# A graph attention kernel: every gather takes 127 rows, and the last row of each tile is fetched by register

### What does this kernel compute?

```python
h = maximum(layernorm(x), 0)
for l in range(2):                      # N = 12500, E = 200000, D = 64, H = 4, DH = 16
    Q, K, V = h @ wq, h @ wk, h @ wv    # per head: [N, H, DH]
    Eh = edge_attr @ we
    s = sum(K[src] * Q[dst] * Eh, -1) / sqrt(DH)
    score = exp(clip(s, -5, 5))
    wV = segment_sum(V[src] * score, dst)
    Z = segment_sum(score, dst)
    h1 = layer_norm(h + (wV / (Z + 1e-6)) @ wo + bo, g1, be1)
    h = layer_norm(h1 + relu(h1 @ w1 + b1) @ w2 + b2, g2, be2)
out = x + h
```

### What does the change do?

The partition range of each gather goes from 128 to 127, on the side of the indices and of the destination. SyncE fetches row 127 of each of the eight tiles of every group into the same `kv` slot, with eight one-row DMAs, and no whole tiles; `sp_kv` is gone, and VectorE waits for two semaphores per group instead of one. GpSimd makes all of a layer's 1563 calls. SyncE's and VectorE's loops are no longer unrolled by four passes, as the pattern now repeats with each pass.

```diff
@@ -74,11 +74,7 @@
 LAST_TILES = -(-E // P) - (GROUPS - 1) * TILES
 assert 0 < LAST_TILES <= TILES
 IDX_AHEAD = RING
-TILE_EVERY = 8
-SP_TILES = GROUPS // TILE_EVERY
-SP_ROWS = P // TILE_EVERY
-QUADS = ITERS // 4
-assert ITERS == 4 * QUADS + 1 and SP_TILES == 2 * QUADS and TILE_EVERY == 2 * RING
+POOL_ROWS = P - 1
 PIECES = ((0, 3), (3, 6), (6, 8))
 
 
@@ -114,8 +110,7 @@
         rel = sb("rel", [P, GROUPS + 2, TILES])
         carry_rel = sb("carry_rel", [P, GROUPS + 1])
 
-        sp_all = sb("sp_all", [1, SP_TILES * P], I32)
-        sp_kv = sb("sp_kv", [P, 2, 2 * D])
+        sp_all = sb("sp_all", [1, EDGE_TILES], I32)
         src_slot = sb("src_slot", [P, RING, TILES], I32)
         kv = sb("kv", [P, RING, TILES, 2 * D])
         attr = sb("attr", [2 * D, RING, GE // 2])
@@ -228,7 +223,7 @@
         indices_loaded = sem("indices_loaded")
         attr_loaded = [sem(f"attr_loaded{s}") for s in range(RING)]
         q_win_loaded = [sem(f"q_win_loaded{s}") for s in range(2)]
-        sp_kv_fetched = [sem(f"sp_kv_fetched{k}") for k in range(2)]
+        kv_row_fetched = [sem(f"kv_row_fetched{s}") for s in range(RING)]
         kv_gathered = [sem(f"kv_gathered{s}") for s in range(RING)]
         q_pad_zeroed = sem("q_pad_zeroed")
         sums_zeroed = [sem(f"sums_zeroed{l}") for l in range(L)]
@@ -371,43 +366,22 @@
             def attr_group(g):
                 return edge_attr_t[bass.ds(g, 1)].rearrange("a h f e -> (a h f) e")
 
-            def fetch_rows(l, t, j, s, first_quad, last_quad):
-
-                ahead = 4 * j + s + 1
-                tile, part = divmod(ahead, TILE_EVERY)
-                parts = (0, part) if first_quad and ahead == 1 else (part,)
-                if last_quad and tile == 2:
-                    return
-                k = 2 * t + tile
-                if part == 0 and (tile == 2 or not first_quad):
-                    sp.wait_ge(msg_ready, done(l * GROUPS + TILE_EVERY * (k - 2) + TILE_EVERY - 1))
-                    sp.sem_inc(sp_passed, 1)
-                for c in parts:
-                    _, rows = nc.values_load_multi_w_load_instructions(
-                        sp_all[0:1, bass.ds(k * P + c * SP_ROWS, SP_ROWS)],
-                        engines=[mybir.EngineType.SP], min_val=0, max_val=NP_ - 1,
-                        skip_runtime_bounds_check_because="an edge's source is a node, so below N")
-                    for r, row in enumerate(rows):
-                        p = c * SP_ROWS + r
-                        sp.dma_start(sp_kv[p:p + 1, tile % 2, :], kv_table[l][bass.ds(row, 1), :])\
-                            .then_inc(sp_kv_fetched[tile % 2], 16)
-
-            def load_pass(l, t, j, first_quad=False, last_quad=False, fetch=True):
-
-                i = 4 * t + j
-                _, firsts = nc.values_load_multi_w_load_instructions(
-                    base_all[0:1, bass.ds(RING * i, RING)], engines=[mybir.EngineType.SP], min_val=0, max_val=NP_ - 1,
-                    skip_runtime_bounds_check_because="a group's first target is a node, so below N")
-                for s in range(RING):
-                    n = l * GROUPS + 4 * i + s
-                    sp.wait_ge(edge_projected, done(n - RING))
-                    sp.dma_start(attr[:, s, :], attr_group(4 * i + s)).then_inc(attr_loaded[s], 16)
-                    sp.wait_ge(query_spread, done(n - 2))
-                    sp.dma_start(q_win[:, s % 2, :], q_table[l][bass.ds(firsts[s], WIN), :]).then_inc(q_win_loaded[s % 2], 16)
-                    if s == 0 and not (first_quad and j < LAG):
-                        load_nsum(l, i - LAG, l * GROUPS + 4 * i - 2)
-                    if fetch:
-                        fetch_rows(l, t, j, s, first_quad, last_quad)
+            def load_group(l, i, s):
+
+                n = l * GROUPS + 4 * i + s
+                sp.wait_ge(edge_projected, done(n - RING))
+                sp.dma_start(attr[:, s, :], attr_group(4 * i + s)).then_inc(attr_loaded[s], 16)
+                first = sp.value_load(base_all[0:1, bass.ds(4 * i + s, 1)], min_val=0, max_val=NP_ - 1)
+                sp.wait_ge(query_spread, done(n - 2))
+                sp.dma_start(q_win[:, s % 2, :], q_table[l][bass.ds(first, WIN), :]).then_inc(q_win_loaded[s % 2], 16)
+                sp.wait_ge(msg_ready, done(n - RING))
+                sp.sem_inc(sp_passed, 1)
+                _, rows = nc.values_load_multi_w_load_instructions(
+                    sp_all[0:1, bass.ds((4 * i + s) * TILES, TILES)], engines=[mybir.EngineType.SP], min_val=0,
+                    max_val=NP_ - 1, skip_runtime_bounds_check_because="an edge's source is a node, so below N")
+                for t, row in enumerate(rows):
+                    sp.dma_start(kv[POOL_ROWS:P, s, t, :], kv_table[l][bass.ds(row, 1), :])\
+                        .then_inc(kv_row_fetched[s], 16)
 
             def load_nsum(l, j, written, w=PAIR):
                 if written is not None:
@@ -429,16 +403,16 @@
             with sp.If(bad < 1):
                 for l in range(L):
                     wait_tables(l)
-                    for j in range(4):
-                        load_pass(l, 0, j, first_quad=True)
-                        if j == 0:
+                    for i in range(LAG):
+                        for s in range(RING):
+                            load_group(l, i, s)
+                        if i == 0:
                             zero_sums(l)
-                    with sp.Fori(1, QUADS - 1) as t:
-                        for j in range(4):
-                            load_pass(l, t, j)
-                    for j in range(4):
-                        load_pass(l, QUADS - 1, j, last_quad=True)
-                    load_pass(l, QUADS, 0, fetch=False)
+                    with sp.Fori(LAG, ITERS) as i:
+                        for s in range(RING):
+                            load_group(l, i, s)
+                            if s == 0:
+                                load_nsum(l, i - LAG, l * GROUPS + 4 * i - 2)
                     load_nsum(l, LAST, (l + 1) * GROUPS, QUAD)
             with sp.Else():
                 for l in range(L):
@@ -487,14 +461,13 @@
                         pool.sem_inc(pool_passed, 1)
                         for t in range(tiles):
                             nc.gpsimd.indirect_dma_start(
-                                out=kv[:, s, t, :], out_offset=None, in_=kv_table[l][:, :],
-                                in_offset=bass.IndirectOffsetOnAxis(ap=src_slot[:, s, t:t + 1], axis=0),
+                                out=kv[0:POOL_ROWS, s, t, :], out_offset=None, in_=kv_table[l][:, :],
+                                in_offset=bass.IndirectOffsetOnAxis(ap=src_slot[0:POOL_ROWS, s, t:t + 1], axis=0),
                             ).then_inc(kv_gathered[s], 16)
 
                     with pool.Fori(0, (ITERS - 1) // GATHER_PASSES) as trip:
                         for k in range(GATHER_PASSES * RING):
-                            gather_group(l * GROUPS + GATHER_PASSES * RING * trip + k, k % RING,
-                                         TILES - int(k % TILE_EVERY == TILE_EVERY - 1))
+                            gather_group(l * GROUPS + GATHER_PASSES * RING * trip + k, k % RING)
                     for s in range(RING - 1):
                         gather_group((l + 1) * GROUPS - RING + s, s)
 
@@ -1083,21 +1056,13 @@
                 v.tensor_scalar(carry_onehot[:, s % RING, :], iota_ps[0:WIN], carry_rel[0:WIN, bass.ds(g, 1)], None,
                                 ALU.is_equal).then_inc(carry_onehot_built, 1)
 
-            def use_keys(l, t, j, s, n, last_pass):
-
-                by_sp = j % 2 == 1 and s == RING - 1
-                tail = s == RING - 1
-                a_quad = 4 * TILES - 2 * int(tail)
-                a_layer = QUADS * a_quad + (LAST_TILES if tail else TILES)
-                so_far = TILES * (j + 1) - ((j + 1) // 2 + (TILES - LAST_TILES) * int(last_pass)) * int(tail)
-                mine = TILES - int(by_sp)
-                dve.wait_ge(kv_gathered[s], 16 * (l * a_layer + so_far) + 16 * a_quad * t)
+            def use_keys(l, i, s, n, last_pass):
+
+                lacking = (TILES - LAST_TILES) * (l + int(last_pass)) if s == RING - 1 else 0
+                dve.wait_ge(kv_row_fetched[s], 16 * TILES * (l * ITERS + i + 1))
+                dve.wait_ge(kv_gathered[s], 16 * (TILES * (l * ITERS + i + 1) - lacking))
                 dve.wait_ge(edge_projected, done(n))
-                last = v.tensor_tensor(prod[:, 0:mine], kv[:, s, 0:mine, 0:D], e_bank[:, 0:mine], ALU.mult)
-                if by_sp:
-                    dve.wait_ge(sp_kv_fetched[j // 2], 16 * P * (l * QUADS + t + 1))
-                    last = v.tensor_tensor(prod[:, mine], sp_kv[:, j // 2, 0:D], e_bank[:, mine], ALU.mult)
-                last.then_inc(key_used, 1)
+                v.tensor_tensor(prod[:], kv[:, s, :, 0:D], e_bank[:], ALU.mult).then_inc(key_used, 1)
 
             def use_queries(n):
```

(37 more changed lines are left out.)

### What does the profiler show before the change?

One profiled execution on the slowest core, in us unless ns is written; L12 is line 12 of the kernel. 1 busy time (PEld: TensorE's weight loads), 2 busy tenths in 40 slices (PEclk: granted clock), 3 DMA queues, 4 the chain that ended last, 5 costly groups with the idle time before them and its releaser, 6 DMA issues.

```text
span 4049.7 us, 95344 instructions
## 1 busy us (share of the span) xinstructions
PE 3071.8 (76%) x21419; PEld 2910.4 (72%) x21419; DVE 2462.7 (61%) x8678; ACT 1025.3 (25%) x2034; POOL 2935.7 (72%) x3091
## 2 busy tenths in 40 slices
PE   5687878787787778877848777777877778777776
PEld 3677777776777777777838777776777777777775
DVE  6466566666656566666635665656666666656666
ACT  4222222222222222222212222222222222222222
POOL 2777777777777777777647777777777777777774
PEclk8677777777777767677657676667666676666766
DMA  5333333333333333333223333333333333333331
GB/s 169 119 93 90 92 94 90 92 90 94 90 92 89 94 90 91 92 92 92 81 89 89 91 87 87 88 90 88 87 88 89 88 87 88 88 90 88 87 88 54
DMA packets 333269, 369.97 MB, mean 91 GB/s; under 512 B 193890, under 2 KB 231907, under 8 KB 332739
## 3 DMA queue, kind: packets, MB, share of 16 engines
q0 software_dynamic: 98496, 201.92, 18.8%
q1 hardware_dynamic: 163204, 143.21, 12.4%
q10 hardware_dynamic: 71168, 21.41, 2.2%
HBM read 328.18 MB, written 38.04 MB: 90 GB/s over the span
## 4 chain that ended last, share of the span: by engine, by line
POOL 69%; issue 23%; SPq 2%; PE 2%; DVE 2%; DMA 1%; POOLq 1%; ACT 0%; ACTq 0%; DVEq 0%
POOL kv L489 69%; SPq L392 1%; DMA sums<-zeros 0%; PE acc_bank L619 0%; PE q_bank L609 0%; POOLq L487 0%; SPq L386 0%; POOLq L485 0%; DMA q_table<-kv 0%; PE e_bank L600 0%; DMA q_table<-zeros 0%; DMA kv<-kv_table,src_slot 0%; PE e_bank L638 0%; DMA nsum<-sums 0%; PE hid_bank L561 0%
## 5 line engine op out<-in xcount | busy, mean ns | idle before, releaser
L489 POOL DMA_INDIRECT kv<-kv_table,src_slot x3078 | 2931.9, 953 | 1067.2 <-issue 1066.3
L600 PE MATMUL e_bank<-we_sb,attr 128*128 128x128 f32 x3136 | 735.0, 409 | 864.5 <-DVE prod L1096 483.9
L600 PEld LDWEIGHTS e_bank<-we_sb,attr 128*128 128x128 f32 x3136 | 635.6, 300 | 917.0 <-issue 485.1
L609 PE MATMUL q_bank<-q_win,onehot_t 80*128 80x64 f32 x6272 | 977.0, 322 | 0.0
L609 PEld LDWEIGHTS q_bank<-q_win,onehot_t 80*128 80x128 f32 x6272 | 936.9, 236 | 52.6 <-issue 52.6
L1096 DVE TENSOR_TENSOR prod<-kv,e_bank 128x512 f32<-128x512 f32 (+1 forms) x392 | 266.2, 679 | 1069.3 <-DMA kv<-kv_table,src_slot 1048.7
L619 PE MATMUL acc_bank<-msg,onehot_f 128*80 128x68 f32 x6272 | 790.0, 308 | 36.1 <-ACT onehot_f L773 36.0
L619 PEld LDWEIGHTS acc_bank<-msg,onehot_f 128*80 128x80 f32 x6272 | 763.2, 223 | 36.8 <-ACT onehot_f L773 36.8
L762 ACT CAST onehot_t<-t_bank 80x1024 f32<-80x1024 bf16 x393 | 396.2, 1008 | 526.1 <-PE t_bank L593 508.5
L773 ACT CAST onehot_f<-onehot 128x640 f32<-128x640 bf16 x392 | 284.1, 725 | 468.6 <-issue 398.5
L767 ACT ACTIVATE msg<-clip 128x32 f32<-128x32 f32 x392 | 89.9, 229 | 1136.5 <-DVE clip L1115 1102.9
(11 more groups left out here) (125 smaller groups left out, 2240.0 us busy)
## 6 DMA issues: line engine op xcount, KB each, us to landing
attr<-in_edge_attr_t SPq DMA_DIRECT2D x392, 256.0 KB
sp_kv<-kv_table SPq DMA_DIRECT2D x6144, 0.5 KB
kv<-kv_table,src_slot POOLq DMA_INDIRECT x3078
sums<-carry ACTq DMA_DIRECT2D x392, 21.2 KB
q_win<-q_table SPq DMA_DIRECT2D x392, 20.0 KB
sums<-zeros SPq DMA_DIRECT2D x8, 850.0 KB, 6.9
nsum<-sums SPq DMA_DIRECT2D x94, 68.0 KB
kv_table<-kvq ACTq DMA_DIRECT2D x47, 128.0 KB
```

What stands on the lines that cost most here:

```text
L489: nc.gpsimd.indirect_dma_start(out=kv[:, s, t, :], out_offset=None, in_=kv_table[l][:, :], in_offset=bass.IndirectOffsetOnAxis(ap=src_slot ...
L600: last = pe.matmul(e_bank[:, t::TILES // 2, :], attr[:, s, t * P:(t + 1) * P], we_sb[:, l, :], start=True, stop=True)
L609: last = pe.matmul(q_bank[:, t, :], onehot_t[:, s % 2, t, :], q_win[:, s % 2, :], start=True, stop=True)
```

### How long did it take before?

| | before |
|---|---|
| time, median of 3 runs | 4046.05 us (4043.48 to 4049.9) |
| profiled execution | 4051.53 us, span 4049.7 us |
| granted TensorE clock, mean | 0.695 |
| GpSimd (POOL) busy | 2935.7 us (72%), 3091 instructions |
| TensorE (PE) busy | 3071.8 us (76%) |
| VectorE (DVE) busy | 2462.7 us (61%) |
| ScalarE (ACT) busy | 1025.3 us (25%) |
| gather queue q0 | 98496 packets, 201.92 MB, 18.8% of 16 engines |
| SyncE's queue q1 | 163204 packets, 143.21 MB, 12.4% |

### What was predicted before the run?

GpSimd's gather calls were taken to bound the kernel: 4046 us before, + 60 for 48 more calls, - 8 for one row less per call, gave 4098 us, range 3600 to 4170.

### Did it help?

| | before | after |
|---|---|---|
| time, median | 4045.04 us (4043.48 to 4049.9, 4 runs) | 11033.82 us (11031.16 to 11039.12, 4 runs) |
| profiled execution, span | 4049.7 us | 11031.0 us |
| gathers | 3078 | 3126 |
| busy of one gather on GpSimd, mean | 0.953 us | 2.549 us |
| GpSimd idle before gathers | 1067.2 us | 3009.8 us |

The account below looks back on a forecast made before the run.

Parts of the forecast that it names:

- theory R: GpSimd's pauses belong to a store of about 1024 entries per engine: some 190 expected at 61 rows; no chance given.
- GpSimd bounds the kernel and its calls set the pace: Whole kernel before: 3078 calls start 1.25 us apart, 3850 us, without waiting for another engine; VectorE follows.
- 48 more calls at 1.25 us are +60 us: GpSimd's path: whole tiles taken back from SyncE make 3126 calls instead of 3078, +60 us.
- One row less takes some 8 us off in all: GpSimd's gathers: 23 us off if all busy time went with rows; about a third taken, 8 us.
- cheaper path: GpSimd's gathers: an uneven gather built 15% cheaper in busy time gives 3670 us; faster had chance 0.43.
- dearer path: GpSimd's gathers: an uneven gather may cost more; called possible, no size given; slower had chance 0.53.
- SyncE's one-row fetches, 228 ns each and sent ahead, are free: SyncE: eight fetches per group take under 2 us of its 10 us, about two groups ahead.
- The ring of four groups hides a later landing: Gathered rows: on fewer engines a gather lands later than 4.0 us, which the four-group ring should hide.

### Why was the prediction wrong?

The forecast was 4098 us, between 3600 and 4170; the kernel took 11033.82 us. It had the direction and missed the size by 6.9 ms.

**The main cause.** A gather of 127 rows keeps GpSimd busy 2.549 us, one of 128 rows 0.953 us, and GpSimd's gathers are what the whole kernel waits for. Over all calls the busy time grew by 7969.6 - 2931.9 = 5037.7 us, 72 in 100 of the growth of the span (6981.3 us). With the gathers widened to 128 rows, SyncE's fetches sent to a side tile and all the rest of the change kept, the kernel took 4112.22 us. What the width does is seen in the packets and in a kernel with eight widths side by side. The row packets of a gather of 128 rows run up to 16 at once; those of one of 127 rows run alone for 82% of their time, and 240 packets of 32 and 28 B come beside them. The author's estimate from these counts is that 128 rows go as 8 to each of 16 engines and 127 rows all to one. The counts of the other widths fit such a dealing too, each time over the largest number up to 16 that divides the rows: 14 engines at 126 rows (14 packets of 4096 B and 14 of 512 B), 4 at 124 (12 of 4096 B and 4 of 3584 B), one at 61 (7 of 4096 B and 1 of 2560 B), and in the kernel of mixed widths all eight together. The busy time of a call follows the rows per engine of that estimate: 31 (124 rows) took 1298 ns, 61 took 1664 ns, 127 took 2547 ns, about 13.1 ns for each row per engine. By the same estimate the engines without rows have 4 B for each row of one with rows (7620 B over 15 engines at 127 rows), so all 16 shares grow alike, and the runs can't tell the share of one engine from the sum of all 16 (16 x 8 = 128 to 16 x 127 = 2032).

**The second part.** The other 1942.6 us of the growth are idle time, nearly all of it pauses of GpSimd of about 5.3 us, one in eight calls (390 of them, 2051 us, in place of gaps of 0.30 us). Each ends about 1 us after the last packet of the gathers under way. They vanish with 128 rows, with 126, 124 and 61, and in the kernel of mixed widths; they stay (4.3 us each) with seven of 127 and one of 128 in each group of eight. (The kernels with 124 and 61 rows, with mixed widths and with seven of 127 take the missing rows from a fixed place of the table by plain DMAs, and ran once each.) So they came only with several calls of 127 rows close together, and they lasted until the gathers had drained. What GpSimd waits for in them is open. The store of 1024 entries per engine is theory R's estimate, and no run shows one. It would fit both kernels with pauses: eight calls of 128 entries fill it, and so would the 905 entries of seven calls of 127 rows and one of 128, with the next call. But it does not explain by itself that calls of 61 rows (62 entries), seventeen of which would overfill it, never paused.

**The steps of the prediction, one by one.**

- GpSimd bounds the kernel and its calls set the pace: right, after as before; its gathers hold 72% of the chain that ended last and "issue" another 26%.
- 48 more calls at 1.25 us are +60 us: right. The kernel with full-width gathers, which has these calls, is 59.7 us above before.
- One row less takes some 8 us off in all: this is the step that failed. It took the busy time as going with the count of rows. One row less added 1.60 us to every call instead; by the estimate above the rows per engine went from 8 to 127. Even where it goes well the saving is small: 112 rows took 952 ns where 128 took 971.
- The prediction had read the 32 packets per call, two for each of 16 engines, and that 127 can't be dealt evenly; it named a cheaper path and a dearer one, and put a price on the cheaper one alone (15% off, a figure that came from no row). The dearer path could have been bounded from the same row: if one engine had to take all rows, it would have 127 instead of 8, and a cost that went wholly with that count would be 16 times as high. A range that ended 72 us above the point estimate left this out.
- SyncE's one-row fetches, 228 ns each and sent ahead, are free: right. They took 228 ns after too (3136 of them, eight for each of 392 groups, where the prediction counted 3126), and with them kept and the gathers widened nothing was lost.
- The ring of four groups hides a later landing: right for VectorE, whose wait for rows is only GpSimd's pace seen from its side. The size was misread, as the 4.0 us before were the landing of the stores that fill the tables; a gather's last row packet ended 2.2 us after the call's start before and 6.9 us after. But in the pauses GpSimd itself stands still until about 1 us after the last packet of the gathers, where the ring doesn't help, and the prediction had no such term.

### What carries over to other kernels?

Before cutting a gather by a row, look at how its count divides: calls of 127, 61 and 124 rows, whose packets fit one, one and four engines instead of sixteen, took 2547, 1664 and 1298 ns, where 128 rows took 971. If a gather must be made smaller, try a multiple of 16: 112 and 64 rows took 952 and 908 ns. 126 rows, whose packets fit 14 engines, cost 49 ns more a call in a kernel of their own and 16 ns more among mixed widths. And where the profile can't price a change of shape on the line that bounds the kernel, measure that one line at several shapes first; one run with eight widths settled it here.

### What did the runs show of the hardware that was not expected?

- Each gather of 127 rows came with 240 packets (225 of 32 B and 15 of 28 B) that one of 128 rows doesn't have. What they are for is not shown; their 7620 B are 4 B for each row and each of the 15 engines that have no rows by the estimate above.
- Small operations of VectorE were held by the gathers. The clip of the logits took a median of 177 ns before and 1337 ns after. Its rows (ns min/median/max) before, after, and in the kernel with gathers of 124 rows:

```profile
L1115 DVE TENSOR_SCALAR clip<-logit x392: 168/177/423, 92.6 to 4011.0; 128x32 f32<-128x32 f32 x196
L1080 DVE TENSOR_SCALAR clip<-logit x392: 170/1337/1975, 111.2 to 10990.7; 128x32 f32<-128x32 f32 x196
L1078 DVE TENSOR_SCALAR clip<-logit x392: 166/181/644, 95.6 to 5137.7; 128x32 f32<-128x32 f32 x196
```

  In the timeline two such operations end with the gather that runs beside them (5005.87 + 1.75 and 5006.10 + 1.52 are both 5007.62; the gather from 5005.08 ends at 5007.63):

```profile
5005.08 2.55 POOL L463 DMA_INDIRECT kv<-kv_table,src_slot  x1 [0.30 <-issue]
5005.87 1.75 DVE L1080 TENSOR_SCALAR clip<-logit 128x32 f32<-128x32 f32 x1
5006.10 1.52 DVE L1051 TENSOR_TENSOR onehot<-iota_bank,rel 128x640 bf16<-128x640 f32 x1
```

  This holds throughout. All 298 clips (of 392) that took over 300 ns after end within 5 ns of the end of a gather. So do, within 7 ns, the 30 such clips before and the 92 with gathers of 124 rows, which the medians hide. The first half microsecond of a gather held no clip: after, every clip that was held began 0.57 us or more after the gather's start, and the 59 that began up to 0.56 us after it took their usual time (the earliest held one before began at 0.53 us). By these times (an estimate: 0.95 - 0.53 and 2.55 - 0.57) a gather of 0.95 us can hold such an operation for some 0.4 us, and one of 2.55 us for some 2 us.

  VectorE's busy time rose from 2462.7 to 3090.6 us, 372 us of it in the clip (80.3 to 451.9 us), which cost nothing here, since VectorE waits 7120.0 us for gathered rows. Why a gather holds VectorE, and for its later part only, is not shown.
- TensorE's mean granted clock fell from 0.695 to 0.559, and its busy share from 76% to 30%; whether the one comes from the other is not shown. It is off the path in both (2% and 0% of the chain).
